# A four-layer network with a recurrent layer: a wait for a DRAM copy moved into the recurrence, weight loads on semaphores of their own, low parts formed elsewhere, and a verdict ahead of the last statistics

**Profiler page.** One profiled execution on the slowest core, in us unless ns is written; L12 is line 12 of the kernel. 1 busy time (PEld: TensorE's weight loads), 2 busy tenths in 40 slices (PEclk: granted clock), 3 DMA queues, 4 the chain that ended last, 5 costly groups with the idle time before them and its releaser, 6 DMA issues. The chain is left out here.

```text
span 3720.8 us, 102442 instructions
## 1 busy us (share of the span) xinstructions
PE 3507.0 (94%) x31974; PEld 2970.3 (80%) x31974; DVE 2367.6 (64%) x6299; ACT 2116.1 (57%) x5882; POOL 1666.0 (45%) x2591
## 2 busy tenths in 40 slices
PE   7999899999999999969999999999999969979999
PEld 4656565656565665569999999999999969979998
DVE  5868787878778787833333333343333359988898
ACT  4979797979788787834443333333333324345554
POOL 2746464646465565600013333333334436556665
PEclk9999999999999999989999999999999979989999
DMA  6232323333232314111110000000002100000000
GB/s 222 69 101 74 99 77 93 83 94 82 85 90 66 101 58 118 48 73 45 51 40 0 0 0 0 0 0 0 0 17 62 62 16 1 1 31 18 35 35 35
DMA packets 202834, 193.93 MB, mean 52 GB/s; under 512 B 35745, under 2 KB 191137, under 8 KB 199457
## 3 DMA queue, kind: packets, MB, share of 16 engines
q1 hardware_dynamic: 171168, 177.15, 15.3%
q10 hardware_dynamic: 31360, 12.87, 1.3%
HBM read 123.30 MB, written 66.58 MB: 51 GB/s over the span
## 5 line engine op out<-in xcount | busy, mean ns | idle before, releaser
L197 PE MATMUL bank<-h,w_hh 128*128 128x128 f32 x8032 | 933.8, 275 | 0.0
L197 PEld LDWEIGHTS bank<-h,w_hh 128*128 128x128 f32 x8032 | 917.0, 192 | 0.0
L242 ACT ACTIVATE h<-bank,bg 128x128 f32<-128x128 f32 x1008 | 370.4, 367 | 818.2 <-PE bank L197 818.1
L1611 ACT ACTIVATE Pr<-bank,nmx 128x256 f32<-128x256 f32 x1568 | 724.0, 479 | 96.5 <-DVE nmx L1749 81.8
L1541 POOL TENSOR_TENSOR Pr<-Pr,rden 128x768 f32<-128x768 f32 x392 | 575.8, 1469 | 379.8 <-DVE rden L1828 379.8
L1749 DVE TENSOR_REDUCE nmx<-bank 128x1 f32<-128x256 f32 x1568 | 555.5, 416 | 173.6 <-PE bank L1955 167.8
L288 DVE SCALAR_TENSOR_TENSOR inp<-bank,b_in,tz 128x256 f32<-128x256 f32 x196 | 85.8, 479 | 696.3 <-ACT tz L225 696.3
L1966 PE MATMUL bank<-ident,Pr 128*128 128x128 f32 x3136 | 463.2, 285 | 17.4 <-POOL Pr L1541 14.8
L1966 PEld LDWEIGHTS bank<-ident,Pr 128*128 128x128 f32 x3136 | 335.4, 142 | 136.2 <-POOL Pr L1541 68.6
L1533 POOL COPY kg<-kT 128x64 f32 x1568 | 309.1, 244 | 296.2 <-DMA row<-ix 276.8
L1620 ACT ACTIVATE PT<-bank 128x512 f32<-128x512 f32 x784 | 427.3, 602 | 24.4 <-PE bank L1966 21.9
(11 more groups left out here) (263 smaller groups left out, 6480.6 us busy)
## 6 DMA issues: line engine op xcount, KB each, us to landing
v_rows<-v_padded SPq DMA_DIRECT2D x168, 232.0 KB, 3.3
vg<-v_windows SPq DMA_DIRECT2D x1176, 32.0 KB, 2.1
first_gates<-gate_sums SPq DMA_DIRECT2D x28, 512.0 KB, 2.6
gate_sums<-first_gates SPq DMA_DIRECT2D x28, 512.0 KB, 3.6
v_padded<-vpad SPq DMA_DIRECT2D x56, 232.0 KB, 2.1
X<-in_x SPq DMA_DIRECT2D x8, 1568.0 KB, 15.6
vg<-v_windows ACTq DMA_DIRECT2D x392, 32.0 KB, 2.2
x_backup<-X SPq DMA_DIRECT2D x8, 1568.0 KB, 6.0
```

What stands on the lines that cost most here:

```text
L197: ins = pe.matmul(bank[m][:, tt * COLS:(tt + 1) * COLS], w_hh[:, k, m * 128:(m + 1) * 128], prev[:, k, :], start=False, stop=(k == NH - 1) ...
L242: act.activation(h[:, 2 * q + tt, m, :], bank[m][:, tt * COLS:(tt + 1) * COLS], ACT.Tanh, bias=bg[:, 0, m:m + 1]).then_inc(s_h, 1)
L1611: act.activation(Pr[:, par, j, :], bank[j][:, 0:KEYS], ACT.Exp, bias=nmx[:, par, j:j + 1], accum_out=den[:, par, j:j + 1])\
```

**Timings so far.**

- median of 3 runs: 3720.85 us (3720.38 to 3724.54)
- the profiled execution, its own time: 3722.6 us
- its span in the profile: 3720.8 us
- mean granted TensorE clock: 0.977 of full
- layer 0 ends, by the last DVE operation: 1582.0 us
- the recurrence's block: 1586.4 to 3025.5 us
- layers 2 and 3: 3025.5 to the end

**Task.**

```python
# layer 1, applied to _gn(x)
xn = (x - mean) * rsqrt(var + 1e-5) * gamma + beta      # per channel over the batch
seq = xn as (8, 3136, 128)
inp = tanhshrink(seq @ w_in.T + b_in)                   # 128 -> 256, v - tanh(v)
xgate = inp @ w_ih.T + b_ih + b_hh                      # 256 -> 512
def step(h, xg):
    h_new = tanh(xg + h @ w_hh.T)                       # 512 -> 512
    return h_new, h_new
hs = scan(step, 0, xgate)
x = x + (hs @ w_out.T + b_out)                          # 512 -> 128
```

**Change tried.** Six edits; in the changed file the lines stand up to 24 further down.

1. The wait for the backup (`s_bak`, 8 stores) leaves the end of layer 0's SP stream. DVE waits for it inside the recurrence, ahead of the first turn that writes X.
2. The ten loads come in another order and increment four semaphores: `w_in`; `gamma` and `beta`; `w_ih` and `w_out`; the biases, `w_hh` and `b_out`. Each engine waits for what it reads.
3. ACT makes the high part of `w_in` ahead of the root, and those of `w_ih` and `w_out` behind it.
4. The low parts of `w_in` and `w_ih` are formed by DVE, that of `w_out` by POOL once the first columns are normalised. The sum of the two gate biases moves behind the first normalisation.
5. The verdict (four operations and the flag) moves from behind the last statistics to the place around the last `add_y`.
6. `bn_aggr` of the 8 images moves ahead of the branch; in the rare path it is done again there (`s_agg`).

```diff
         def second_vector(dve):
...
             with dve.Fori(0, RS) as r:
                 body(r + RS)
                 piece_stats(dve, r, NBLK - W7, 0, 0)
+            d = inp[:].rearrange("p a c -> p (a c)")
+            dve.wait_ge(s_h, 4 + NH * 2 * PA)
+            dve.wait_ge(s_inp, PM + 2)
+            dve.wait_ge(s_mid, 1)
+            dve.tensor_tensor(d, h[:, 3].rearrange("p k c -> p (k c)"), mid[:].rearrange("p k c -> p (k c)"),
+                              ALU.subtract).then_inc(s_ver, 1)
...
+            dve.tensor_reduce(okc[:, 0:1], d, AXX, ALU.min).then_inc(s_ver, 1)
             add_y(dve, PA - 1 - PW, 1, WARM - 2)
+            dve.wait_ge(s_verp, 2)
+            dve.tensor_scalar(flag[:], bank[0][0:1, 0:1], 127.5, None, ALU.is_lt).then_inc(s_flag, 1)
             piece_stats(dve, RS, NBLK - W7, 0, 0)
             for n in range(B):
                 piece_stats(dve, n, NBLK - 1, 1, 0)
             dve.wait_ge(s_st, B * NBLK)
             passed(dve)
+            for n in range(B):
+                dve.bn_aggr(mvi[:, n, :], x2s[:, n * NBLK * 6:(n + 1) * NBLK * 6]).then_inc(s_mvw, 1)
...
             @block.sync
             def _(sp):
-                    sp.dma_start(dst, src, allow_slow_non_contiguous=True).then_inc(s_w, 16)
+                for dst, src, loaded in ((w_in[:], a["w_in"], s_win), (vecs[:, 0:1], a["gamma"], s_vec),
+                                         (vecs[:, 1:2], a["beta"], s_vec), (w_ih[:], a["w_ih"], s_wio),
+                                         (w_out[:], a["w_out"], s_wio), (b_in[:], a["b_in"], s_whh),
+                                         (bg[:, 0, :], a["b_ih"], s_whh), (bg[:, 1, :], a["b_hh"], s_whh),
+                                         (w_hh[:], a["w_hh"], s_whh), (vecs[:, 2:3], a["b_out"], s_whh)):
+                    sp.dma_start(dst, src, allow_slow_non_contiguous=True).then_inc(loaded, 16)
...
             def _(pool):
-                pool.wait_ge(s_w, 16 * NWL)
-                for n, (w, parts) in enumerate(((w_in, pin), (w_ih, pih), (w_out, pout))):
-                    pool.wait_ge(s_wh, n + 1)
-                    pool.tensor_tensor(parts[1][:], w[:], parts[0][:].bitcast(F32), ALU.subtract).then_inc(s_ws, 1)
+                pool.wait_ge(s_wh, 3)
+                pool.wait_ge(s_xa, 2)
+                pool.tensor_tensor(pout[1][:], w_out[:], pout[0][:].bitcast(F32), ALU.subtract).then_inc(s_wo, 1)
...
             def _(act):
                 gn_scalar(act, 0)
-                act.wait_ge(s_w, 16 * NWL)
-                for w, parts in ((w_in, pin), (w_ih, pih), (w_out, pout)):
-                    act.activation(parts[0][:], w[:], ACT.Copy).then_inc(s_wh, 1)
+                act.wait_ge(s_win, 16)
+                act.activation(pin[0][:], w_in[:], ACT.Copy).then_inc(s_wh, 1)
                 act.wait_ge(s_bn, 11)
                 act.activation(mu[:, 2:3], mu[:, 1:2], ACT.Sqrt).then_inc(s_bnr, 1)
+                act.wait_ge(s_wio, 32)
+                for w, parts in ((w_ih, pih), (w_out, pout)):
+                    act.activation(parts[0][:], w[:], ACT.Copy).then_inc(s_wh, 1)
+                act.wait_ge(s_vec, 32)
                 act.activation(okc[:, 1:2], vecs[:, 0:1], ACT.Tanh)
-                act.wait_ge(s_bn, BN_STEPS)
+                act.wait_ge(s_whh, 80)
...
             def _(dve):
                 gn_vector(dve, 0)
-                dve.wait_ge(s_w, 16 * NWL)
...
+                dve.wait_ge(s_wh, 1)
+                dve.tensor_tensor(pin[1][:], w_in[:], pin[0][:].bitcast(F32), ALU.subtract).then_inc(s_ws, 1)
+                normalise(dve, 0, 0, 0)
+                dve.wait_ge(s_wh, 2)
+                dve.tensor_tensor(pih[1][:], w_ih[:], pih[0][:].bitcast(F32), ALU.subtract).then_inc(s_ws, 1)
+                dve.wait_ge(s_whh, 80)
                 link(dve.tensor_tensor(bg[:, 0, :], bg[:, 0, :], bg[:, 1, :], ALU.add))
+                shrink(dve, 0, 0, 0)
+                normalise(dve, 1, 1, 2)
...
-                    sp.wait_ge(s_bak, 16 * B)
```

More of the change, by code:

```diff
@@ L125, in rnn @@
         flag = sb("flag", [1, 1], U32)
-        s_w = sem("rnn_weights_loaded")
+        s_win, s_vec, s_wio = sem("w_in_loaded"), sem("gamma_beta_loaded"), sem("w_ih_w_out_loaded")
+        s_whh, s_wo = sem("w_hh_and_biases_loaded"), sem("w_out_split")
+        s_agg = sem("stats_aggregated_again")
         s_bn = sem("batchnorm_steps")
@@ L325, in first_tensor @@
             pre_product(pe, 0, 0)
+            pe.wait_ge(s_ws, 2)
+            pe.wait_ge(s_wo, 1)
+            pe.wait_ge(s_whh, 80)
             with pe.Fori(0, WB) as k:
@@ L361, in first_scalar @@
             pre_tanh(act, 0, 0)
+            act.wait_ge(s_bn, BN_STEPS)
             with act.Fori(0, WB) as k:
@@ L485, in _ @@
             def _(sp):
-                for dst, src in ((w_in[:], a["w_in"]), (w_ih[:], a["w_ih"]), (w_hh[:], a["w_hh"]), (w_out[:], a["w_out"]),
-                                 (vecs[:, 0:1], a["gamma"]), (vecs[:, 1:2], a["beta"]), (vecs[:, 2:3], a["b_out"]),
-                                 (b_in[:], a["b_in"]), (bg[:, 0, :], a["b_ih"]), (bg[:, 1, :], a["b_hh"])):
-                    sp.dma_start(dst, src, allow_slow_non_contiguous=True).then_inc(s_w, 16)
+                for dst, src, loaded in ((w_in[:], a["w_in"], s_win), (vecs[:, 0:1], a["gamma"], s_vec),
[4 more added lines that the diff above has]
+                    sp.dma_start(dst, src, allow_slow_non_contiguous=True).then_inc(loaded, 16)
                 with sp.Fori(0, WB) as k:
@@ L591, in _ @@
                 n_bn[0] += 5
+                dve.wait_ge(s_vec, 32)
                 link(dve.tensor_tensor(mu[:, 2:3], mu[:, 2:3], vecs[:, 0:1], ALU.mult))
@@ L637, in _ @@
                         again_vector(dve, r * PM + PA, r * PM + PM, r * PM + PM, r * (B * NBLK) + B * NBLK)
-                for n in range(B):
-                    dve.bn_aggr(mvi[:, n, :], x2s[:, n * NBLK * 6:(n + 1) * NBLK * 6]).then_inc(s_mvw, 1)
+                    for n in range(B):
+                        dve.bn_aggr(mvi[:, n, :], x2s[:, n * NBLK * 6:(n + 1) * NBLK * 6]).then_inc(s_agg, 1)
             @block.tensor
@@ L1170, in program @@
         s_w4 = sem("group_matrix_loaded")
+        s_bak = sem("x1_saved")
         X = sb("X", [C, B * HW + L])
```

31 lines of the change are left out of this document (10 added, 21 removed).

**Estimate beforehand.** PE, busy 94% of the span, was taken as the bound, so only the recurrence's two ends could gain. Start -13.3, end -3.4 and nothing between gave -16.7, from 3720.85 to 3704.1 us, range 3700.0 to 3709.0.

**After the run.** The kernel needs nearly the same time, 0.38% less.

The changed kernel takes **3705.88 us** (median of 7 runs, 3697.79 to 3709.26), the kernel before 3720.38 (7 runs beside it, 3715.86 to 3724.54): ratio 0.9962, 95% interval 0.9953 to 0.9971, faster by 14.5 us. Run again in a later session, beside 15 runs of before, the ratio was 0.9955 (0.9942 to 0.9969). The forecast was 3704.1, range 3700.0 to 3709.0. The profiled execution took 3706.38 us for a span of 3704.6, 16.2 less than before's span of 3720.8.

The account below looks back on a forecast made before the run.

Parts of the forecast that it names:

- (a): Start: with the backup's wait off SP, the recurrence's block opens 0.4 us after DVE's last operation, saving 4.0 us.
- (b): Start: DVE no longer waits for all ten loads between group norm and first small step, saving 6.15 us.
- the rival of a late `w_in`: Start: `w_in` lands late behind the backup, the root follows at 1597.0 instead of 1588.6, total 3712.5 us; chance 0.07.
- (c): Start: DVE's small steps no longer slowed by POOL's subtractions beside them, saving 3.4 us in all.
- (d): Start: DVE forms `w_in_lo` ahead of the first normalisation, +0.45; the biases' sum moves behind it, -0.20; together +0.25 us.
- (e): Start: `w_ih_lo` on DVE takes 1.23 us, hidden within DVE's 2.91 us wait for the first tanh, by 0.2.
- My slower rival: Last 28 turns of pairs: a DVE loop waits 3.5 us for code in each of 14 turns, total 3753; chance 0.02.
- (h): End: the verdict beside POOL's split after ACT's last state holds POOL up, +0.8 us, bounds 0 and 2.1.
- (f): End: the verdict leaves the path behind the last statistics, -3.03 us; the flag and its gap ahead of them cost +0.3.
- (g): End: aggregations ahead of the branch, so flag load and branch run beside them, -1.5 us; lower bound 0.
- the end gives back what it gains: End: sequencer doesn't run ahead (+1.5), POOL held up by all four verdict operations (+1.3), total 3706.9 us; chance 0.2.
- The 3.5 us behind the branch shrink: End: PE and DVE branch at different times; with the gap behind the branch gone, total 3700.6 us; chance 0.1.

Follow-up runs that it names:

- u_backup: Changed kernel with SP's wait for the backup put back at the end of layer 0 and DVE's taken out: 3709.97 us, timed once, in the profiled execution.
- u_pool_low: Changed kernel with the low parts of `w_in` and `w_ih` back on POOL: 3706.39 us, timed once, in the profiled execution.
- v_verdict_late: Changed kernel with the verdict's four operations and the flag behind the statistics and aggregations: 3717.76 us, timed once, in the profiled execution.
- v_aggr_late: Changed kernel with the eight aggregations put back behind the branch: 3704.95 us, timed once, in the profiled execution.
- w_again: The changed kernel run again, unchanged, in a later session: 3704.0 us (5 runs), ratio 0.9955 to the kernel before.
- v_short_branch: Changed kernel with the rare path left out, each engine branching over a single semaphore increment: 3703.43 us, timed once, in the profiled execution.
- w_next: Changed kernel plus four increments ahead of the first loop, verdict behind POOL's last `h_lo`, flag loaded between statistics, `w_in_lo` inside the group norm: 3699.77 us, ratio 0.9949 to before.
- v_pad4: Changed kernel with four increments of an otherwise unused semaphore on DVE ahead of the warm-up's loop: 3700.29 us, timed once, in the profiled execution.
- w_end_only: Kernel before with only the new end (verdict around the last `add_y`, aggregations ahead of the branch): 3713.76 us (11 runs), ratio 0.9987.
- u_one_wait: Changed kernel with ACT and DVE again waiting for all ten loads ahead of the first steps: 3711.78 us, timed once, in the profiled execution.

**Why the prediction was right, and where it was not.**

**Start, -13.3 forecast, -13.39 measured.** (a) The block opened 0.49 after the last copy, for 0.4 forecast; u_backup puts this term at 3.92 for 4.0. (b) No idle time ahead of the first small step: it came 4.02 after the opening, for 4.03. `w_in` landed at 1588.4, 4.6 after the opening, for 4.5 forecast: it was in time by 1.3 us, and the rival of a late `w_in` is dead. (c) None of the changed kernel's small steps was held up; u_pool_low brought 3.23 back. From the first small step to the first product the changed kernel is 3.33 shorter than before, for the 3.15 that (c) and (d) forecast together. One size in (c) was off: line 582's like takes 0.23, so beside POOL it lost 0.23 and not 0.3. (d) `w_in_lo` took 0.43 for 0.42. (e) `w_ih_lo` took 1.22 for 1.23 and `w_out_lo` waited for it (2.12), as the row of contention said; the biases' sum ended at 1597.50 and the first `shrink` started at ACT's tanh, 2.69 after the product (2.66 in the earlier trace rows): hidden.

One step inside (b) was mis-sized, with little harm: the slack of the last landing. I gave it one us, and it was **0.36**: counted from the opening it came at 12.8 for 12.3 forecast. I had taken the loads' tail from before's one row. Over the profiles of this start it varies: in v_verdict_late, v_aggr_late and w_again the biases' sum did not wait for it, in v_short_branch and w_next it made the tanh 0.14 late. What moves it wasn't tried.

**Between the ends, 0 forecast, +1.08 measured. This step failed.** I had looked at the loops' work and their waits, and concluded "the loops are the same". Their instructions are; their place isn't, and that costs 1.05 us (v_pad4 and the table). My slower rival had the right subject and the wrong size: it looked for a fetch from memory in each turn, 3.5 us each. The real stand is 0.22 to 0.24 us, of which 0.08 a turn is lost for good, and it is no such fetch: the DMA records of 1660 to 1950 hold five packets of instructions for 14 turns, and as many in v_pad4, where nothing stands.

**End, -3.4 forecast, -5.70 measured. The sum was mis-sized**, in (f) and (g) and by a length that had no term; (h) came within its bounds:

- (h) POOL's cast was later by 0.42 and `h_lo` by 0.64 in all, for 0.8 (bounds at the state 0.5 and 1.05). DVE went first and its subtraction held the cast. The cast then held the square (0.98 for 0.69), the square held `h_lo` (1.48 for 1.28), and `h_lo` stretched DVE's third operation from 0.43 (in v_verdict_late) to 1.37. The reduction ran at its 0.69. The Trainium skill, SBUF — State Buffer, section "Who interferes with whom", has both: an instruction with two inputs in SBUF or in a two-port mode contends, a `tensor_reduce` never does. The trace agrees.
- (f) forecast -3.03, measured -3.61 (v_aggr_late against before). I kept a gap of 0.25 in front of what follows the statistics; there is none beyond the branch's own. That was 4.16 from the last statistics to the first aggregation, for my 4.50, because 3.1 us passed behind the branch and not 3.5. The flag, forecast at +0.3, cost 0.07, since the statistics start within it.
- (g) forecast -1.5, measured -1.73. Behind the branch 2.9 us pass in the changed kernel, where I took 3.5 from before's one row. That row was of a branch taken together with PE's; the edit takes PE's 5 us earlier. The rest of the stage came as forecast, within 0.2. From the last statistics to the next block I forecast 5.2 and it is 4.48. (f) and (g) together: -5.34 for -4.53.
- What no term had is the product's length: -1.04, by the granted clock. In thirteen profiles the same product took 1.66 to 2.90 us, with no order by kernel (1.66 in the first profile of the changed kernel, 2.62 in its second). It varies between executions of one kernel, so the comparison is better made without it: then the end gave 17.63 to 12.97, **-4.66** (w_end_only: 12.92), a little beyond my bound of -4.5.

**The sum.** In the two profiles -16.2 stands beside the forecast -16.7: +1.1 in the loop, -2.3 at the end, and +1.8 from layer 0 and the last layers, whose code is the same and whose length varies from one execution to the next. Over the medians the gain is 14.5 and, later, 15.3 us. The difference from 16.7 is the loop's 1.05, and probably before's one profile, which lay 2.2 above its own median: its loads landed 1.1 later than in w_end_only, the only other profile with that start. Two profiles don't settle how often; that stays open. By distances, with the start counted from w_end_only's (-12.3), the loop (+1.05) and the end without its product (-4.7), the gain is 15.9. Of the two parts the start alone gives 13.4 by its timing, which includes the loop's 1.05, and the end alone 5.6. Their sum of 19.0 is more than the whole kernel gained; each has an interval of several us, so the timings don't show whether the parts add up more closely than that.

That the total lies so near the forecast is partly luck: the loop's loss and the end's larger gain have opposite signs. And the prediction's own range doesn't follow from its bounds: with -10.3 for the start and 0 for the end it would reach 3710.5, not 3706.5.

The rival "the end gives back what it gains" fell: the sequencer did run ahead (the flag's load is at 3004.8, 0.2 after the first aggregation started), and POOL lost 0.64 and not 2.1. "The 3.5 us behind the branch shrink" came true by a sixth, and where the gap shrank, PE and DVE branched at different times, as the rival had it.

**What to carry to other kernels.**

A wait is worth moving when the trace shows what is late next, and by how much: here the last landing had 0.36 us left in one execution and was late in two others, so a start that is faster by more than that gains little unless the last load lands sooner too (in w_next the product came 0.30 sooner and the tanh 0.16). Put a branch's condition early, so that its load and as much as can be of the jump lie beside work: here 2.3 us of the jump are still left; and when DVE and POOL become ready on the same event, let the one on the path go first. After any edit ahead of a loop compare the length of its turns, for its place alone can cost.

**What the runs showed of the hardware.**

- DVE stood for 0.22 to 0.24 us once in each of 14 turns of a loop (0.47 to 0.50 in the first) in seven profiles with the same code ahead of it; four increments ahead of the loop took that away, and 1.05 us of the total with it.
- Behind DVE's taken branch over the long rare path 2.8 to 3.1 us passed in nine profiles, and 3.5 to 3.7 in the three where PE branched at the same time. PE's own branch took 3.40 to 3.96 us over the long path and 0.22 over a body of one increment; packets of instructions moved in these gaps, and none at the short branch.
- The same twelve matmuls took 1.66 to 2.90 us in thirteen profiles, by the granted clock (1.00 in the shortest, 0.55 in before's); PE had the same work ahead of them in all.
- Reading the flag took DVE's sequencer 0.55 us beside running statistics (w_next), which took 4.82 us with it and 4.81 without.
- From the opening of the block to the landing of its tenth load it took from 11.9 (u_one_wait) to 13.3 us (v_short_branch), with the same loads in the same order behind the same backup.
